# Reordering the start-up of a two-layer grouped matmul: one load, ScalarE's first tiles, and VectorE's first mask

### What is the reference?

```python
def _L0(x, subjects, weights, biases):            # x (128, 32, 512), weights (32, 32, 32)
    w, b = weights[subjects], biases[subjects]
    return jnp.einsum('bct,bcd->bdt', x, w) + jnp.transpose(b, (0, 2, 1))

def _L1(x, adapter_mapping, W, b, lora_As, lora_Bs):   # W (512, 512), rank 16, 32 slots
    base_out = jnp.einsum('bti,oi->bto', x, W) + b
    lora_h = jnp.einsum('bti,bir->btr', x, lora_As[adapter_mapping])
    return base_out + 2.0 * jnp.einsum('btr,bro->bto', lora_h, lora_Bs[adapter_mapping])

x = x + _L0(x, itok_B_0_31, L0_weights, L0_biases)
return x + _L1(x, itok_B_0_23, L1_W, L1_b, L1_lora_As, L1_lora_Bs)
```

### What was edited?

The transfer of x of tile 2 is issued ahead of the transfer that spreads b0's table over the partitions. ScalarE's list for the first tiles is rewritten: the block matrix of tile 3 (`place_w(3)`) comes ahead of the A blocks of tile 1, hi of h of tile 0 ahead of `b_mid` of tile 0, hi of h of tile 1 ahead of `b_mid` of tile 2 and of the A blocks of tile 3; the loop starts at tile 2 in place of tile 1. On VectorE the mask and transpose of h of tile 0 come ahead of `b_t` of tile 0. No operation is added or taken away.

```diff
--- before.py
+++ after.py
@@ -188,9 +188,10 @@
             for n in range(PARTS):
                 sp.dma_start(a_raw[:, slots_of(n, PARTS), :],
                              lora_a[:, slots_of(n, PARTS), :]).then_inc(a_in[n], 16)
+            sp.dma_start(x_raw[2][:], x_tiles[2]).then_inc(x_in[2], 16)
             sp.dma_start(b0_all[:].rearrange("p s d -> p (s d)"),
                          biases[:, 0:SLOTS * ROWS].to_broadcast([P, SLOTS * ROWS])).then_inc(b0_in, 16)
-            for t in range(2, XS):
+            for t in range(3, XS):
                 sp.dma_start(x_raw[t][:], x_tiles[t]).then_inc(x_in[t], 16)
 
             for t in range(TILES):
@@ -347,8 +348,8 @@
             act.wait_ge(a_first_in, 16 * PER_TILE)
             act.copy(a_places(0, 0), a_first_by_chunk).then_inc(a_hi_done, 1)
             first_hi_of_x2t(1)
-            act.wait_ge(lo_rows_done, 1)
-            mid_of_b(0)
+            act.wait_ge(s_done, 1)
+            place_w(3)
             for n in range(PARTS):
                 act.wait_ge(a_in[n], 16)
             hi_of_a(1)
@@ -359,12 +360,17 @@
 
 
             hi_of_ht(0)
+            act.wait_ge(lo_rows_done, 1)
+            mid_of_b(0)
+            hi_of_a(2)
             mid_of_b(1)
             hi_of_x2t(2)
-            act.wait_ge(s_done, 1)
-            place_w(3)
-            hi_of_a(2)
-            for t in range(1, TILES):
+            place_w(4)
+            hi_of_ht(1)
+            mid_of_b(2)
+            hi_of_a(3)
+            hi_of_x2t(3)
+            for t in range(2, TILES):
                 left = TILES - 1 - t
                 if left >= 1:
                     mid_of_b(t + 1)
@@ -457,7 +463,6 @@
             dve.wait_ge(blk_done, 3)
             dve.tensor_tensor(s_all[:], s_all[:], eye4[:].to_broadcast([P, SLOTS, ROWS]), ALU.add).then_inc(s_done, 1)
             first_lo_of_x2t(1)
-            parts_of_b(0)
             dve.wait_ge(mask_done, 1)
             dve.wait_ge(b1_done, 1)
 
@@ -490,6 +495,7 @@
 
             mask_and_turn_h(0)
             lo_of_ht(0)
+            parts_of_b(0)
             sum_x2t(2)
             parts_of_b(1)
             move_out(0)
```

### What did one profiled run look like?

How to read it: one execution, slowest core, us unless ns; L and a number is a source line. 1 busy time by engine, 2 the same in 40 slices (tenths; PEclk the granted TensorE clock), 3 DMA queues, 4 the chain that set the end, 5 groups by cost and what they waited for, 6 DMA issues and landing times.

```text
span 163.4 us, 4309 instructions
## 1 busy us (share of the span) xinstructions
PE 154.2 (94%) x1162; PEld 150.3 (92%) x1162; DVE 123.9 (76%) x284; ACT 98.2 (60%) x352; POOL 116.3 (71%) x296
## 2 busy tenths in 40 slices
PE   3999587999999999999999999999999999999992
PEld 1689577999999999999999999999999999999991
DVE  3496666977787778887788778887778777878772
ACT  4462577666666676676667676666666667665510
POOL 1780699977787778877787778877778777884400
PEclk9999999999999999999999999999999999999999
DMA  4989775466665555467655555646655455534113
GB/s 118 390 239 356 285 209 163 149 193 193 185 175 149 164 158 160 181 195 195 195 171 160 161 167 149 180 178 195 197 191 186 135 170 133 111 121 126 64 64 128
DMA packets 14252, 28.74 MB, mean 176 GB/s; under 512 B 2450, under 2 KB 2707, under 8 KB 14228
## 3 DMA queue, kind: packets, MB, share of 16 engines
q1 hardware_dynamic: 11378, 19.80, 33.1%
q0 software_dynamic: 2560, 8.39, 22.3%
q10 hardware_dynamic: 290, 0.28, 0.6%
HBM read 20.08 MB, written 8.39 MB: 174 GB/s over the span
## 4 chain that ended last, share of the span: by engine, by line
PE 82%; DMA 7%; POOL 2%; ACT 2%; ACTq 2%; issue 2%; POOLq 0%; DVE 0%; DVEq 0%
PE out_ps L512 67%; PE x2t_ps L512 15%; DMA b_raw<-in_lora_b,b_row_of 7%; ACTq L134 1%; POOL first_b L259 1%; ACT w_cat L327 1%; POOL w_raw L250 1%; ACT b_mid L313 0%; POOL bias L228 0%; POOL w_cat L236 0%; ACT L290 0%; ACTq L286 0%; ACT first_b L305 0%; ACTq L288 0%; DVE out_sb L485 0%
## 5 line engine op out<-in xcount | busy, mean ns | idle before, releaser
L512 PE MATMUL out_ps<-w_cat,x2t_hi 128*128 128x256 f32 (+1 forms) x512 | 81.7, 301 | 0.0
L236 POOL TENSOR_TENSOR w_cat<-a_raw,w_cat 128x64 fp32r<-128x64 f32 x124 | 52.1, 451 | 28.5 <-ACT w_cat L327 28.4
L512 PEld LDWEIGHTS out_ps<-w_cat,x2t_hi 128*128 128x128 f32 x512 | 71.3, 190 | 0.1
L512 PE MATMUL out_ps<-w_cat,x2t_lo 128*128 128x256 f32 (+1 forms) x256 | 44.9, 298 | 0.0
L512 PEld LDWEIGHTS out_ps<-w_cat,x2t_lo 128*128 128x128 f32 x256 | 38.1, 192 | 0.0
L243 POOL DMA_INDIRECT b_raw<-in_lora_b,b_row_of x32 | 33.1, 1036 | 5.3 <-issue 4.7
L512 PE MATMUL x2t_ps<-w_blk,x_raw 128*128 128x128 f32 x256 | 35.0, 281 | 1.7 <-issue 1.7
L512 PEld LDWEIGHTS x2t_ps<-w_blk,x_raw 128*128 128x128 f32 x256 | 32.8, 195 | 2.9 <-issue 2.2
L313 ACT ACTIVATE b_mid<-b_raw,lo_rows 128x512 fp32r<-128x512 f32 x32 | 23.2, 724 | 13.9 <-DVE b_t L446 11.7
L327 ACT CAST w_cat<-a_raw 128x64 fp32r x124 | 21.2, 241 | 15.2 <-PE out_ps L512 14.9
L296 ACT CAST x2t_hi<-x2t 128x512 fp32r<-128x512 f32 x30 | 18.6, 621 | 19.2 <-DVE x2t L424 19.2
(11 more groups left out here) (40 smaller groups left out, 69.8 us busy)
## 6 DMA issues: line engine op xcount, KB each, us to landing
x_raw<-in_x SPq DMA_DIRECT2D x32, 256.0 KB, 3.9
out<-out_sb SPq DMA_DIRECT2D x31, 256.0 KB, 3.6
w_raw<-in_w SPq DMA_DIRECT2D x4, 256.0 KB, 4.6
a_raw<-in_lora_a SPq DMA_DIRECT2D x4, 256.0 KB, 5.6
b_raw<-in_lora_b,b_row_of POOLq DMA_INDIRECT x32, 4.1
b_all<-in_biases SPq DMA_DIRECT2D x1, 512.0 KB, 8.2
s_all<-in_w SPq DMA_DIRECT2D x1, 256.0 KB, 2.9
s_all<-in_w ACTq DMA_DIRECT2D x1, 256.0 KB, 3.7
```

Source lines behind the costliest of these rows:

```text
L236: last = pool.tensor_tensor(a_place(1, t, j), a_of(slots[j]), a_place(0, t, j).bitcast(fp32), ALU.subtract)
L512: return pe.matmul(out_, left, right, start=start, stop=stop, skip_group_check=True)
```

### How long did it take before?

| quantity | value |
|---|---|
| time, median of 3 runs | 164.58 us (164.26 to 165.52) |
| the profiled execution: its own time / its span | 165.17 us / 163.4 us |
| TensorE (PE) busy | 154.2 us, 94% of the span |
| VectorE (DVE) busy | 123.9 us, 76% |
| GpSimd (POOL) busy | 116.3 us, 71% |
| ScalarE (ACT) busy | 98.2 us, 60% |
| PE busy from 16.40 to 19.70 us | 1.62 of 3.30 us; the DMA engines moved 338 GB/s |
| PE busy from 19.70 to 26.40 us | 5.19 of 6.70 us |
| PE busy from 26.40 to 140.00 us | all of it; no PE wait listed from 26.4 us on |
| b0's table (`b_all`), issue to landing | 512 KB, 8.2 us |

### Did it help?

Change in run time: -1.2%.

| | before | after |
|---|---|---|
| median time | 165.05 us (164.26 to 166.43) | 162.78 us (162.64 to 163.62) |
| ratio after / before | | 0.988, 95% interval 0.9836 to 0.9924 |
| span of the profiled execution | 163.4 us | 160.8 us |
| PE busy | 154.2 us, 94% | 153.9 us, 96% |

The account below looks back on a forecast made before the run. TensorE was taken to bound the kernel. Winning 0.4 to 0.9 us of the first stop and about 1.2 us of the second gave 1.6 to 2.1 us, likeliest 1.8: 162.8 us, range 162.0 to 164.2.

Parts of the forecast that it names:

- the start's gain reaches the end: TensorE, never idle from 26.40 us to 140 us, should pass on to the end what the start gains.
- The second stop: TensorE's 1.51 us wait ahead of h by B of tile 1; earlier hi of h wins about 1.2 us.
- The first stop: TensorE's 1.69 us wait ahead of tile 2's first-layer product, x queued behind b0's table; 0.4 to 0.9 us won.
- the steps listed up to `b_t` of tile 0: After `s_all` at 14.2 us: four blocks, A cast, hi of h, `b_mid`, VectorE's `b_t`, done at 18.0 to 18.6 us.
- The other side: Later table and `b_t` keep h by B waiting; a late sum of tile 2 or 3 loses a microsecond: about 166.5 us.

### Why the forecast of 162.8 us came out right, though one of its two terms was not what it seemed

**The main cause of the gain.** TensorE bounds the kernel and stopped for 1.51 us where it adds h by B of tile 1 to the output (h is a tile's product with its A blocks), because ScalarE had not yet made hi of h of that tile: its list had `b_mid` of tile 2 ahead of it, which needs a gather landing near 22.5 us, and then the blocks of tile 4 and the A of tile 3. With this order on ScalarE changed and nothing else, the kernel took 163.55 us against 165.47 (ratio 0.9905, interval 0.987 to 0.994). With this order alone put back in the changed kernel the gain was gone (165.95 us, ratio 1.0041), TensorE stopped 2.45 us there, and ScalarE showed 2.53 us of idle time for the gather. With the old order there but the gather issued 6.5 us earlier the gain was back (162.75 us, ratio 0.983). ScalarE works in the order of its list, so a wait for a transfer at the head of it holds work that is ready: in the kernel with the old order put back the transposed h lay there from 22.50 us until ScalarE took it up at 25.37 us. For 0.75 us of that, until 23.25, ScalarE still stood idle for the gather; for the other 2.12 us it did `b_mid`, blocks and A, which that wait had pushed back. The Trainium skill, in "PSUM — Partial Sum Buffer", section "Engine vs sequencer instructions", says that "ScalarE/VectorE/GpSimdE queues are strict FIFO"; the trace agrees, by the 2.87 us for which the ready h lay behind those three.

In the kernel before itself ScalarE idled only 0.31 us for the gather, since the blocks of tile 3 and A of tile 2, also ahead, kept it busy until shortly before the landing; what was in front of h there was the list as a whole. The transposed h was ready at 22.39 us (22.08 plus 0.31), and `b_mid` from 22.51 us, the blocks of tile 4 and A of tile 3 took until 25.10. VectorE's and ScalarE's timelines of the kernel before:

```profile
22.08 0.31 DVE L474 STREAM_TRANSPOSE ht<-h_m 128x128 f32<-128x128 f32 x1
...
20.50 0.89 ACT L319 COPY w_blk<-s_all 32x32 f32 x4
21.52 0.68 ACT L327 CAST w_cat<-a_raw 128x64 fp32r x4
...
23.59 0.90 ACT L319 COPY w_blk<-s_all 32x32 f32 x4 [0.36 <-issue]
24.51 0.68 ACT L327 CAST w_cat<-a_raw 128x64 fp32r x4
```

**That the start's gain reaches the end: right.** The second half of tile 4's product with `w_cat`, well behind both stops, started at 35.60 us before and at 33.07 after, 2.53 us earlier, and the spans differ by 2.6 us (163.4 and 160.8). From 60 to 140 us TensorE is never idle in either trace.

**The second stop: right in its mechanism, somewhat small in size.** It was put at 1.2 us won of 1.51, with hi of h of tile 1 ready near 22.7 us. It was ready earlier, at 22.21 us plus 0.30, and h by B of tile 1 started at 22.88 us without a wait, so all of the 1.51 us went. Alone this move was worth 1.6 us by the measured ratio (1.0 to 2.2 by its interval). One detail was misread: the forecast had h moved ahead of `b_mid`, blocks and A alike, but in the new list the blocks of tile 4 still stand ahead of it. They cost nothing, as they were done by 21.2 us (20.29 plus 0.89) and the transposed h came only at 22.17.

**The first stop: the wrong step.** The forecast took the 1.69 us ahead of tile 2's product as the price of x behind b0's table, and 0.4 to 0.9 us of it as won by asking for x sooner. The start of h by B of tile 0 did move from 18.96 to 18.22 us, inside that range, but no run shows x's order to be worth that. TensorE's line of before for that step:

```profile
18.96 0.48 PE L512 MATMUL out_ps<-b_t,ht_hi 128*128 128x256 f32 x2
```

Asked for ahead of the table without the rest, x landed early and the kernel took 165.33 us against 165.47 (ratio 1.0006, interval 0.9973 to 1.0038); with only x put back in the changed kernel it took 162.75 us against 162.78 with x early. The second comparison cannot exclude a few tenths: the interval of the ratio with x put back is 0.9825 to 0.9952, about 1 us to either side. Two reasons stand in the traces. The next step, h by B of tile 0, needs hi of h and `b_t` of that tile, and in the changed kernel `b_t` was done at 18.16 us with tile 2's product started at 16.34, and at 18.05 with x put back and the product started at 17.44; with x early TensorE waited 0.82 us for `b_t` in the changed kernel, and 1.07 us for hi of h in the kernel with x's move alone. And the stop of 1.69 us was partly that execution's own: with the same order of loads x landed at 18.0, 17.3 and 16.8 us in three kernels, and TensorE stopped for 1.69, 0.56 and no listed time. Two sizes were off as well. x landed at 15.2 us when asked for first, not near 16.5, and the steps listed up to `b_t` of tile 0 (14.2 us, then 0.9, 0.7, 0.3, 0.7 and 0.7) add up to 17.5 us, not to the 18.0 to 18.6 forecast; that the 18.16 us measured lie in that range is mostly because ScalarE began to place the blocks at 14.89 us, 0.69 later than the forecast has it.

**What the forecast left out.** TensorE also waited for the blocks of tile 3: 0.49 and 0.50 us in the two kernels that had hi of h of tile 1 ahead but the old order for the first tile. With the new order for the first tile that wait is not listed. By the medians the first tile's order is worth about 0.7 us when the other move is there (162.75 and 162.78 us with it, 163.55 and 163.46 without), but the intervals of the ratios overlap (0.9836 to 0.9924 for the whole change, 0.987 to 0.994 for the move alone), so this part is not shown by the times, and no run has the first tile's order by itself. Without the other move it gains nothing (165.95 us with it and x, 165.47 before).

**The other side.** That the later table and the later `b_t` would cost a microsecond did not happen. The table was hardly later: it landed near 17.4 us (9.51 plus 7.9), before near 17.2, and GpSimd began to copy the bias block of tile 2 out of it at 18.29 us in both. VectorE's sum for tile 2 did wait 0.88 us for that block, yet it started at 19.04 us, 0.21 earlier than before. `b_t` of tile 0 did hold TensorE, which was ready for it at 17.40 us, for 0.82 us; but h by B of tile 0 still started 0.74 us earlier than before.

So the total was right within its range, and in part by luck. The term for the first stop was credited to x, read off one execution in which x came late. What the traces show in its place is a little more from the move of tile 1's h than was put down for it (1.51 us for 1.2); a part from the order of the first tile is likely, but not shown.

### What carries over to other kernels?

On an engine that works its list in order, put what needs a late transfer behind what the bounding engine waits for, or issue the transfer earlier from an engine that idles; both won the stop back here, the second with the first tile's new order in place. Before a wait in the profile is counted as a gain, look one step ahead on the same engine: if the next instruction would wait for somebody else until the same time, removing the first wait buys nothing. A wait for a transfer in one profiled execution, in a start-up where the DMA engines are nearly always busy (0.90 here), should be held against a second execution before it is priced.

### What did the runs show of the hardware?

The same 256 KB transfer of x, at the same place in the queue and issued at 9.4 to 9.5 us, took 8.6, 7.9 and 7.3 us to land in three executions, while the 16 DMA engines were busy most of the time (their share from 10.00 to 16.40 us was 0.90 in the kernel before). These 1.3 us of scatter are more than the 0.74 us by which the whole change moved h by B of tile 0. Asked for ahead of b0's table, at 9.0 us, the same transfer landed 6.2 to 6.7 us after its issue in five executions, and the table landed 7.9 us after its own in the changed kernel against 8.2 before.
